# One Householder step of a tridiagonal reduction, its operations put in another order and spread over three engines

### Which function is being tuned?

```python
deg = jnp.sum(A, axis=0) + jnp.sum(A, axis=1) - jnp.diagonal(A)
L = jnp.diag(deg) - A
L_norm = d_inv_sqrt[:, None] * L * d_inv_sqrt[None, :]
_, U = jnp.linalg.eigh(L_norm)
agg = jnp.einsum('mn,bnd->bmd', U.T, features)
```

### What was edited?

- `row_of` multiplies the row of the old pairs (all but the newest two) for the step after the next norm, and takes it from the constant `first`; it stands ahead of the norm on TensorE, a step earlier. `prod_e` and its sum over the old pairs (`ae_old`) stand behind the sum `pp`, between it and the next x.
- The newest two pairs' row values are copied by ScalarE into `on_pairs_sum`, and come back with the matmul of the coefficients; VectorE multiplies them in `ae_new` and sums `ae` over at most five terms.
- The norm's operands (`xx`, `xx_sum`) come before w, and of a step's work on TensorE only `row_of` stands ahead of the norm, for every n.
- `x_parts`: the first part is cast by ScalarE, the two others and the rest are made by GpSimd. `x_scaled` and `side` are made by GpSimd too, `inv_mask` falls away.
- The products of A stand behind the coefficients for n = 2 as well, and the coefficients behind the wait for the parts of x; for n = 1 the coefficients take `on_pairs`.

```diff
-                if j and n > 1:
-                    dve.wait_ge(row_ready, row - row // NB)
-                    mark(scaled(prod_e[:, c0:C, 1:1 + 2 * j], row_e[:, 0:2 * j]), "prod_e")
                 dve.wait_ge(root_ready, row + 1)
                 mark(dve.reciprocal(q, root[:]), "q")
...
-                if j:
-                    after("prod_e")
-                else:
+                if j == 0:
                     dve.wait_ge(panel_kept, row // NB)
-                mark(dve.tensor_reduce(ae, prod_e[:, c0:C, 0:1 + 2 * j], AX.X, ALU.add), "ae", row)
+                    dve.wait_ge(column_ready, row + 1)
+                    mark(dve.tensor_reduce(ae, prod_e[:, c0:C, 0:1], AX.X, ALU.add), "ae", row)
...
                 if j:
                     dve.wait_ge(coef_ready, row - row // NB)
-                    mark(scaled(prod[:, c0:C, 0:2 * j], coef[:, 0:2 * j]), "prod")
+                    mark(scaled(prod[:, c0:C, 0:2 * j], 0, j, coef[:, 0:2 * j]), "prod")
+                    mark(scaled(ae_terms[:, c0:C, 1:1 + 2 * new], j - new, new, coef[:, 2 * j:2 * j + 2 * new]), "ae_new")
                     after("prod")
                     mark(dve.tensor_reduce(corr, prod[:, c0:C, 0:2 * j], AX.X, ALU.add), "corr")
+                    after("ae_new")
+                    mark(dve.tensor_reduce(ae, ae_terms[:, c0:C, 0:1 + 2 * new], AX.X, ALU.add), "ae", row)
                 else:
                     mark(dve.memset(corr, 0.0), "corr")
                 if n > 1:
+                    after("ae", row)
...
-                mark(dve.tensor_scalar(inv_mask[:, c0:C], mask, inv_nb, None, ALU.mult), "inv_mask")
                 if n > 1:
                     after("y_base")
-                    mark(dve.tensor_tensor(y[:, c0:C], y[:, c0:C], corr, ALU.add), "y")
+                    mark(dve.tensor_tensor(y[:, c0:C], y[:, c0:C], corr, ALU.add), "whole", row)
                     whole = y[:, c0:C]
                 else:
                     whole = corr
-                after("inv_mask")
-                mark(dve.scalar_tensor_tensor(out=x_scaled[:, c0:C], in0=x, scalar=tau, in1=inv_mask[:, c0:C], op0=ALU.mult,
-                                              op1=ALU.mult), "x_scaled")
-                if n > 1:
-                    after("y")
-                mark(dve.tensor_tensor(y_scaled[:, c0:C], whole, inv_mask[:, c0:C], ALU.mult), "y_scaled")
-                mark(dve.scalar_tensor_tensor(out=side[:, c0:C], in0=ae, scalar=nb, in1=whole, op0=ALU.mult, op1=ALU.add), "side")
+                    pos["whole", row] = pos["pp", row]
+                if not last and j >= 2:
+                    rows_made[0] += 1
+                    dve.wait_ge(row_ready, rows_made[0])
+                    mark(scaled(prod_e[:, c0:C, 1:1 + 2 * (j - 1)], 0, j - 1, row_e[:, 0:2 * (j - 1)]), "prod_e", row + 1)
+                after("whole", row)
+                mark(dve.scalar_tensor_tensor(out=y_scaled[:, c0:C], in0=whole, scalar=inv_nb, in1=mask, op0=ALU.mult,
+                                              op1=ALU.mult), "y_scaled")
+                if not last:
+                    dve.wait_ge(column_ready, row + 2)
+                    if j >= 2:
+                        after("prod_e", row + 1)
+                    mark(dve.tensor_reduce(ae_terms[:, c0:C, 0], prod_e[:, c0:C, 0:1 + 2 * max(j - 1, 0)], AX.X, ALU.add),
+                         "ae_old", row + 1)
                 after("y_scaled")
                 mark(dve.scalar_tensor_tensor(out=y_scaled[:, c0:C], in0=e_next, scalar=-DELTA, in1=y_scaled[:, c0:C],
                                               op0=ALU.mult, op1=ALU.add), "y_kept")
                 after("y_kept")
+                dve.wait_ge(scaled_ready, row + 1)
                 dve.wait_ge(dot_ready, row + 1)
-                mark(next_x(x_next), "x", row + 1)
+                mark(dve.scalar_tensor_tensor(out=x_next, in0=x_scaled[:, c0:C], scalar=v1, in1=y_scaled[:, c0:C],
+                                              op0=ALU.mult, op1=ALU.subtract), "x", row + 1)
...
                 if n >= 3:
                     after("x", row + 1)
                     mark(dve.tensor_tensor(xx[:, :, c0:C], vwv[:, c0:C, there, 1:3].rearrange("p c t -> p t c"),
                                            x_next.unsqueeze(1).broadcast_to([P, 2, n]), ALU.mult), "xx")
+                    after("xx")
+                    mark(dve.tensor_reduce(xx_sum[:], xx[:, :, c0:C], AX.X, ALU.add), "xx", row + 1)
+                dve.wait_ge(side_ready, row + 1)
                 after("k2")
                 mark(dve.scalar_tensor_tensor(out=w, in0=vt_half[:, c0:C], scalar=k2, in1=side[:, c0:C], op0=ALU.mult,
                                               op1=ALU.subtract), "w", row)
-                if n > 1:
-                    mark(next_x(x_parts[:, c0:C, 0]), "x0")
-                if n >= 3:
-                    after("xx")
-                    mark(dve.tensor_reduce(xx_sum[:], xx[:, :, c0:C], AX.X, ALU.add), "xx", row + 1)
...
+                if not last:
+                    x_on_pairs = on_pairs[:, c0:C, 0:2 * j + 2] if n > 1 else on_pairs_sum[:, 0:2 * j + 2].unsqueeze(1)
+                    mark(dve.tensor_tensor(x_on_pairs.rearrange("p c (j t) -> p c j t", t=2), vwv[:, c0:C, 2:3 + j, 1:3],
+                                           x_next.unsqueeze(2).unsqueeze(3).broadcast_to([P, n, j + 1, 2]), ALU.mult),
+                         "on_pairs", row + 1)
...
+            for p, base, steps, c0 in panels:
+                n = C - c0
+                pool.wait_ge(opened, p + 1)
+                link(pool.memset(x_rest[:], 0.0))
+                for j in range(steps):
+                    row = base + j
+                    here, there = j % 2, 1 - j % 2
+                    x, x_next = vwv[:, c0:C, here, 1], vwv[:, c0:C, there, 1]
+                    nb, whole = off_panel[:, j:j + 1], (y[:, c0:C] if n > 1 else corr_ae[:, 0, c0:C])
+                    pool.wait_ge(dve_did, pos["tau", row])
+                    link(pool.tensor_scalar(x_scaled[:, c0:C], x, tau, inv_nb, ALU.mult, ALU.mult))
+                    pool.tensor_tensor(x_scaled[:, c0:C], x_scaled[:, c0:C], below[:, c0:C, row + 1], ALU.mult)\
+                        .then_inc(scaled_ready, 1)
+                    pool.wait_ge(dve_did, pos["ae", row])
+                    link(pool.tensor_tensor(side[:, c0:C], corr_ae[:, 1, c0:C], nb.broadcast_to([P, n]), ALU.mult))
+                    pool.wait_ge(dve_did, pos["whole", row])
+                    pool.tensor_tensor(side[:, c0:C], side[:, c0:C], whole, ALU.add).then_inc(side_ready, 1)
+                    if n > 1:
+                        pool.wait_ge(x0_ready, row + 1)
+                        link.start(pool.tensor_tensor(x_parts[:, c0:C, 1], x_next, x_parts[:, c0:C, 0], ALU.subtract))
+                        link(pool.tensor_tensor(x_rest[:, c0:C], x_next, x_parts[:, c0:C, 0], ALU.subtract))
+                        pool.tensor_tensor(x_parts[:, c0:C, 2], x_rest[:, c0:C], x_parts[:, c0:C, 1], ALU.subtract)\
+                            .then_inc(parts_ready, 1)
...
+            def coefs(row, j):
+                pe.wait_ge(newest_ready, row - row // NB)
+                pe.wait_ge(dve_did, pos["on_pairs", row])
+                used = 2 * j + 2 * min(j, 2)
+                pe.matmul(coef[:, 0:used], k.ones[:], on_pairs_sum[:, 0:used], start=True, stop=True).then_inc(coef_ready, 1)
...
+            def row_of(row, count):
                 c = (row + 1) // P
-                pe.matmul(row_e[:, 0:2 * j].rearrange("p (j t) -> p j t", t=2), vwv[:, c, j % 2, 2:3].broadcast_to([P, P]),
-                          vwv[:, c, 2:2 + j, 1:3], start=True, stop=True).then_inc(row_ready, 1)
-
-            def products(c0):
...
                         pe.wait_ge(e_ready, row)
                         pe.wait_ge(vt_ready, row)
-                    if n <= 2:
-                        if j:
-                            pe.wait_ge(dve_did, pos["x", row])
-                        norm(j, c0)
+                    if 2 <= j < steps - 1:
+                        if j > 2:
+                            pe.wait_ge(dve_did, pos["prod_e", row])
+                        row_of(row + 1, j - 1)
                     if j:
-                        pe.wait_ge(dve_did, pos["w", row - 1])
-                        row_of(row, j, c0)
-                    if n >= 3:
-                        if j:
-                            pe.wait_ge(dve_did, pos["xx", row])
-                        norm(j, c0)
-                        if j:
-                            pe.wait_ge(dve_did, pos["on_pairs", row])
-                            coefs(j, c0)
+                        pe.wait_ge(dve_did, pos["x" if n <= 2 else "xx", row])
+                    norm(j, c0)
                     if j == 0:
                         pe.wait_ge(dve_did, pos["split", p] if n > 1 else pos["changed", p, C - 1])
-                    elif n > 1:
-                        pe.wait_ge(dve_did, pos["x2", row])
```

(112 more changed lines are left out.)

### Where does the old version spend its time?

The page is one execution under the profiler, slowest core; times in us unless marked ns, Lnnn a source line. Parts: engine busy times, 40 slices in busy tenths (PEclk is TensorE's granted clock), DMA queues, the critical chain, the costliest instruction groups (busy, mean ns, idle before and its releaser), DMA issues. The chain is left out here.

```text
span 5047.2 us, 74717 instructions
## 1 busy us (share of the span) xinstructions
PE 3320.2 (66%) x21632; PEld 2329.3 (46%) x21632; DVE 4145.7 (82%) x23991; ACT 1192.6 (24%) x3560; POOL 275.7 (5%) x251
## 2 busy tenths in 40 slices
PE   4666665555555555666668476656774899849564
PEld 4566555555555555565533222323222466625432
DVE  7898898888888888777799999999898898342476
ACT  1212211222122221222233264444442111000000
POOL 0000000000000000000000032222220000000000
PEclk9955555555555555555578798888886799969766
DMA  2000000000000000000000000000000000000001
GB/s 68 2 2 2 2 2 1 1 1 1 1 1 1 1 1 1 1 1 1 1 1 1 1 1 1 1 1 1 1 1 0 1 1 1 1 0 0 0 0 33
DMA packets 14173, 17.49 MB, mean 3 GB/s; under 512 B 407, under 2 KB 10046, under 8 KB 13758
## 3 DMA queue, kind: packets, MB, share of 16 engines
q1 hardware_dynamic: 13758, 12.67, 0.9%
HBM read 8.47 MB, written 4.19 MB: 3 GB/s over the span
## 5 line engine op out<-in xcount | busy, mean ns | idle before, releaser
L1098 DVE SCALAR_TENSOR_TENSOR lanes<-lanes,rows,poly 128x60 f32<-128x60 f32 x2560 | 603.1, 282 | 11.2 <-DVE poly L1117 2.0
L1106 DVE SCALAR_TENSOR_TENSOR poly<-poly,off,lanes 128x60 f32<-128x60 f32 x2560 | 597.6, 270 | 0.0
L590 PE MATMUL totals<-pp_sum,ones 128*128 128x2 f32 x768 | 225.2, 363 | 411.5 <-DVE pp_sum L424 411.5
L540 PE MATMUL row_e<-vwv 128*128 128x2 f32 (+30 forms) x988 | 301.6, 396 | 217.5 <-DVE x_parts L449 217.5
L551 PEld LDWEIGHTS product<-x_parts,A_parts 128*128 128x128 bf16 x11136 | 405.4, 111 | 42.9 <-DVE A_parts L362 42.9
L590 PEld LDWEIGHTS totals<-pp_sum,ones 128*128 128x128 f32 x768 | 192.2, 311 | 450.5 <-DVE pp_sum L424 450.5
L551 PE MATMUL product<-x_parts,A_parts 128*128 128x3 bf16 x11136 | 360.0, 167 | 41.9 <-DVE A_parts L362 41.9
L540 PEld LDWEIGHTS row_e<-vwv 128*128 128x128 f32 x988 | 258.5, 322 | 231.7 <-issue 231.6
L905 PE MATMUL both_signs<-signs,identb 128*128 128x480 bf16 x320 | 138.3, 432 | 323.5 <-PEq L65 323.2
L869 PE MATMUL gate_ps<-h_sb,u 128*128 128x512 f32 (+1 forms) x504 | 332.2, 771 | 8.9 <-ACT gate L986 8.9
L1004 ACT ACTIVATE signs<-poly 128x1080 bf16<-128x1080 f32 x160 | 176.4, 1103 | 599.6 <-ACTq L65 599.6
(11 more groups left out here) (493 smaller groups left out, 8229.4 us busy)
## 6 DMA issues: line engine op xcount, KB each, us to landing
out_dram<-x_sb SPq DMA_DIRECT2D x4, 1024.0 KB, 7.3
adj_sb<-adj_dram SPq DMA_DIRECT2D x1, 1024.0 KB, 5.8
alpha<-L_gnn_alpha_train_dram SPq DMA_DIRECT2D x1, 256.0 KB
w<-L_gnn_Wg_dram SPq DMA_DIRECT2D x2, 64.0 KB
w<-L_gnn_W_dram SPq DMA_DIRECT2D x2, 64.0 KB
edge_row<-L_gnn_src_dram SPq DMA_DIRECT2D x1, 128.0 KB
edge_row<-L_gnn_dst_dram SPq DMA_DIRECT2D x1, 128.0 KB
x_sb<-x_dram SPq DMA_DIRECT2D x4, 0.5 KB, 10.6
```

The lines of the kernel that those rows point to most:

```text
L540: pe.matmul(row_e[:, 0:2 * j].rearrange("p (j t) -> p j t", t=2), vwv[:, c, j % 2, 2:3].broadcast_to([P, P]), vwv[:, c, 2:2 + j, 1:3], sta ...
L590: pe.matmul(totals[:, 0:2], k.ones[:], pp_sum[:], start=True, stop=True).then_inc(dot_ready, 1)
L1098: pair(dve.scalar_tensor_tensor(out=term[:, way, :], in0=flat, scalar=rows[:, way, row:row + 1], in1=poly[:, b, way, s + 1, :], op0=ALU.su ...
L1106: pair(dve.scalar_tensor_tensor(out=poly[:, b, way, s + 2, :], in0=poly[:, b, way, s, :], scalar=off2[:, way, row:row + 1], in1=term[:, wa ...
```

### How fast was the old version?

| what | before |
|---|---|
| time, median of 3 (lowest to highest) | 5050.77 us (5049.27 to 5051.17) |
| the profiled execution's own time | 5049.09 us |
| its span | 5047.2 us |
| VectorE busy | 4145.7 us (82%) |
| TensorE matmuls busy | 3320.2 us (66%) |
| TensorE weight loads busy | 2329.3 us (46%) |
| ScalarE busy | 1192.6 us (24%) |
| GpSimd busy | 275.7 us (5%), 251 instructions |
| x to next x, n = 4, second to third step of a panel | 411.69 - 406.96 = 4.73 us |
| x to next x, n = 3, fourteen pairs | 1156.11 - 1151.23 = 4.88 us |
| x to next x, n = 2, late in a panel | 2006.88 - 2001.96 = 4.92 us |
| x to next x, n = 1, late in a panel | 2503.61 - 2499.79 = 3.82 us |

### What did the forecast say?

The prediction took the reduction's serial chain of 510 VectorE, TensorE and ScalarE steps to bound. Step gains of 134 us, less 14 us for slower handoffs, gave 4930 us, range 4860 to 5025.

### Did it help?

The kernel now needs 2.5% less time.

| | before | after |
|---|---|---|
| time, median of 3 (lowest to highest) | 5050.77 us | 4925.24 us (4923.99 to 4926.61) |
| ratio after / before | | 0.9752, 95% interval 0.9730 to 0.9774 |
| span of the profiled execution | 5047.2 us | 4924.8 us |
| instructions in it | 74717 | 79102 |

The account below looks back on a forecast made before the run.

Parts of the forecast that it names:

- both waits: Reduction steps: with two tile rows the reciprocal stands behind prod_e; with three the norm's load stands behind the row product, 0.30 us late.
- the gain of the sum ae: Two tile rows: ae takes 0.25 us ahead of what needs it; about 0.12 us of that was to go.
- the limit that it named for four tile rows: Four tile rows: the 48 products behind the coefficients were to bind as well, leaving 0.3 us a step.
- Two tile rows: Steps with two tile rows left: q some 0.35 us earlier, about 0.12 of ae gone, net 0.27 us a step.
- The two small operations on the newest pairs: Two tile rows: VectorE's added operations on the newest pairs were to give back about 0.2 us a step.
- Three tile rows: Norm about 0.38 us earlier; late in a panel prod_e and ae save more than their new place costs: 0.4 us a step.
- Four tile rows: Same as with three tile rows, but the 48 products behind the coefficients bind as well: 0.3 us a step.
- One tile row: Steps with one tile row left: an expected gain of 0.08 us a step, over 126 steps.
- the sum had 134: Gain over the reduction's steps: 128 x (0.27 + 0.4 + 0.3) + 126 x 0.08 = 134 us.
- The 14 us taken off for GpSimd's handoffs: Whole reduction: 14 us subtracted from the summed gain for slower handoffs.
- The other side: GpSimd operations of 0.6 us with handoff delay x's parts 1 us, losing 0.2 us over 384 steps: about 5130 us; slower 0.08.

### Why was the prediction right, and where it missed?

The forecast was 4930 us, 4860 to 5025; the time is 4925.24 us.

A step is read here from the starts of four VectorE operations: x, q (the reciprocal of the root, with which the long run of small operations begins), tau, and pp (the sum behind the products with A).

The main cause: in the kernel before, the row product on TensorE could start only after w, which VectorE makes behind x, and q hung on that product in two ways. With two tile rows q stood behind the correction prod_e, which waited for it: VectorE sat idle 32.5 us for that in 124 steps. With three and four tile rows the row product stood ahead of the norm on TensorE, so the root came late: VectorE waited 42.8 us for it in 127 of the 256 steps, with prod_e and VectorE's own queue close behind. The change makes the row product one step earlier and takes prod_e out of the way of q. The stretch from x to q fell from 2.01 - 2.14 to 1.61 - 1.63 us a step with two to four tile rows. Without the row ahead, and without the two small changes to the coefficients that came with it, but with everything else of the change in place, the kernel took 5039.26 us (the kernel before, run beside it, 5048.15), and with the whole change 4925.24: about 114 of some 125 us hang on this part. The forecast had named both waits, prod_e ahead of q and the norm behind the row product, and both went. That mechanism held; what it had wrong are terms of the sum, above all the gain of the sum ae and the limit that it named for four tile rows.

It does not stand alone. With the parts of x put back on VectorE the kernel took 4991.37 us, so 66 us of the gain need both; with four tile rows the step was then 5.22 us, longer than the 5.12 before. The other parts alone gave nothing: the norm first 5046.49 us, the work moved to ScalarE and GpSimd 5068.45 us, which is slower. Each of them only moved the wait to the next thing that was late. VectorE's own work and the wait for the row product were two limits close to each other: the gaps between VectorE's operations were 0.40 to 0.59 us of a step before with two to four tile rows, and with its load moved alone they grew to 0.93 to 1.25 us. What the row ahead would give with VectorE's full load was not run and stays open.

Point by point:

- Two tile rows, 0.27 us a step forecast, 0.20 measured. The reciprocal was to start 0.35 us earlier and starts 0.38 earlier. The sum ae (the correction's sum over the pairs) was to give 0.12 us and gave 0.01 (q to tau 1.005 to 0.995): it had for the most part run while q2, the operation ahead of it, was still being made. What needs q2 started 0.06 us behind its end before and 0.03 after. The two small operations on the newest pairs were to cost 0.2 us and cost 0.15; pp to x grew by 0.04, which was not in the sum.
- Three tile rows, 0.40 forecast, 0.33 measured: 0.48 from x to q and 0.05 from q to tau, less 0.16 for the operations on the newest pairs and 0.04 ahead of x. The norm was to come 0.38 us earlier and came 0.43 earlier (0.68 instead of 1.11 us behind x), but that is not by itself the gain: with the norm first alone x to q shortened by 0.06 us.
- Four tile rows, 0.30 forecast, 0.295 measured, but for another reason. The 48 products behind the coefficients were to bind. VectorE waited for them 1.0 us in the whole stage, four times. What took back part of the 0.51 us won ahead of q (and 0.08 between q and tau) is VectorE's own work: 0.21 us between tau and pp, and 0.09 between pp and x, where prod_e and its sum now stand.
- One tile row, 0.08 forecast, 0.11 measured.
- The steps together: 124 x (0.295 + 0.330 + 0.202) + 122 x 0.109 = 116 us, where the sum had 134. The 14 us taken off for GpSimd's handoffs were not needed for that: the parts of x ended 1.2 us after x started, nearly as forecast (1.25). They stood in for ae, which gave less, and for the operations ahead of x. So the total came out by terms that missed in both directions, and that it lies within 5 us is in part luck.
- Not forecast: the stage behind the reduction, whose code is the same, is 8 us shorter in the profiled execution (last x to the end of the span 2532.1 us before, 2524.2 after). In four further kernels with parts of the change the same stage took 2523.1 to 2530.4 us, in no order with what was changed, so it is not put down to the change; whole executions of the kernel before spread over 6 us (5044.44 to 5050.64). What moves it is open.
- The other side, three handoffs of 0.6 us each on GpSimd, did not come: the operations took 0.19 to 0.24 us on average, where an estimated 0.18 was forecast, and the parts of x ended no later than before.

The late steps of a panel with four tile rows show the price of the new place. Timeline of after, 28 old pairs (128x224 elements) in prod_e:

```profile
693.82 0.19 DVE L418 TENSOR_REDUCE pp_sum<-v_y_ae 128x2 f32<-128x32 f32 x1
...
693.99 0.38 DVE L375 TENSOR_TENSOR prod_e<-vwv,row_e 128x224 f32<-128x224 f32 x1
694.06 0.50 PEld L609 LDWEIGHTS totals<-pp_sum,ones 128*128 128x128 f32 x2 [0.57 <-DVE pp_sum L418]
...
694.47 0.39 DVE L441 TENSOR_REDUCE ae_terms<-prod_e 128x4 f32<-128x228 f32 x1
...
694.78 0.15 DVE L444 SCALAR_TENSOR_TENSOR y_scaled<-vwv,y_scaled 128x4 f32<-128x4 f32 x1
...
694.97 0.23 DVE L449 SCALAR_TENSOR_TENSOR vwv<-x_scaled,totals,y_scaled 128x4 f32<-128x4 f32 x1
```

x starts 0.91 us after the load for its dot product, where 0.73 us do in an early step with four tile rows (405.22 - 404.49): prod_e (0.38 us) and its sum (0.39 us) fill more than the wait. Over the last eight steps of such panels pp to x is 1.12 us, against 0.93 before.

### What carries over to other kernels?

In a chain of short steps over several engines, look for the operation that stands ahead of the critical one in an engine's order without being needed by it, and ask what it waits for; here, with two tile rows, VectorE stood idle some 0.26 us in a step of the kernel before (32.5 us in 124) for a row product that q, next in its order, did not need, and with three and four the norm on TensorE stood behind the same product. What doesn't depend on the newest result can be computed a step ahead, in the wait for a dot product, with a small correction for the newest terms. Taking load off the busiest engine gained nothing here (5068.45 against 5048.15 us) as long as the next wait lay close behind it, and the handoffs cost; try such a move together with the one that takes the wait away, for alone it can look like a loss.

### What did the runs show of the hardware that was not expected?

- A small GpSimd operation is nearly as quick as a small VectorE one here: mostly 191 to 214 ns on average for 128x1 to 128x4 elements with two inputs (VectorE 150 to 170), but 347 ns with two scalars per partition. The Trainium skill, "GPSIMD Engine Reference", section "3.1 Elementwise — side-by-side cycle accounting", puts GpSimd at about half of VectorE's pace for wide operands and names dispatch on both; at this size the trace shows them some 40 ns apart.
- A wait seems to cost something even when what it waits for has long been done. With the work moved to ScalarE and GpSimd alone, x waits on one more semaphore, for x_scaled, and starts 0.73 us after its dot product's load instead of 0.70 (means of the steps, the same for every number of tile rows); w, with one more for side, starts 0.19 us after xx instead of 0.12. In the step with three tile rows shown for that kernel, side was done at 1150.24 and w started at 1151.09. No run adds such a wait and nothing else.
- GpSimd's third part of x took 0.20 to 0.21 us in most steps and up to 0.32 in late steps with four tile rows, where VectorE's multiplication on_pairs, 128x232 with two inputs in SBUF, took 0.40 us at the same time:

```profile
690.53 0.40 DVE L466 TENSOR_TENSOR x_on_pairs<-vwv 128x232 f32<-128x232 f32 x1
...
690.69 0.31 POOL L543 TENSOR_TENSOR x_parts<-x_rest,x_parts 128x4 bf16<-128x4 f32 x1
```

It ends at 691.00, just behind on_pairs (690.93). The Trainium skill, "SBUF — State Buffer", section "SBUF: two separate sides", states that a VectorE operation with two SBUF inputs and a GpSimd operation lock one another out of a shared port pair; the trace agrees: in all 55 steps with four tile rows in which the GpSimd operation took over 0.215 us, it ended 0.06 to 0.07 us behind on_pairs, however long on_pairs still ran, and in the 72 others it took 0.206 to 0.211. The coefficients wait for on_pairs' sum in those steps, so it cost nothing.
